# First attention group behind two projections, mask loaded by variants, and weight foldings moved into a split first normalisation

### What is the reference?

```python
x = x + local_attention(group_norm(x))      # 8 heads, each position attends a 5x5 window, outside of the image masked
wy = conv1x1(nonlocal_attention(x))         # 1024 queries, 256 max-pooled keys
wy = (wy - mean(wy)) * rsqrt(var(wy) + 1e-5) * gamma + beta     # mean and variance of a channel over all images
x = x + wy
t = tokens(x)                               # 1024 tokens x 128 channels
n = (t - mean(t)) / sqrt(var(t) + 1e-5)     # over the channels of a token
q, k, v = split(n @ w_qkv)                  # 8 heads of 128
t = t + concat(softmax(causal(q @ k.T * scale)) @ v) @ w_proj + b_proj
# then a mixture of experts, a state-space block, a second mixture of experts, each behind such a normalisation
```

### What was edited?

- First stage: the mask has three variants (first row, middle, last row). The first is loaded and cast to bf16 by itself, behind the constants and on their semaphore; the other two follow. Two instead of four pieces are projected ahead of the first group's scores; the third and fourth are projected behind them, and for the first three groups ACT takes the exponential ahead of the pieces' copies.
- The foldings leave the first stage. Each of the two is cut in two pieces: one piece is made during the last unit of the second stage, one behind it, and two in the normalisation, through banks 0 and 1. Their low parts are made by DVE in the same places, the last two at the start of the causal attention.
- The batch normalisation crosses the end of the second stage, which now comes before its sums. The deviations of the tokens from their mean are made by linear parts: `centre` x X, made ahead of the stage's end, plus (`centre` scaled by the channel's factor) x WY, accumulated in the same bank, plus `centre` x shift as a bias. XO itself is made by POOL beside it.
- The first two of the four pieces made ahead of the causal attention are made at the end of the normalisation, once the first half of xl is there. The idle matmuls (20, 1, 3 and 8) of these two places are gone.

```diff
--- before.py
+++ after.py
@@ -461,7 +463,9 @@
         BEFORE5, BEFORE_A = 2, 4
         HIGH_AT = 16
-        FOLD_AT = (11, 26)
+        MASKS_AT = 11
+        FOLDS = (0, 2, 1, 3)
+        DEV0, VAR0 = 2, 6
         TILES, UNITS = 2 * H2 * 4, 2 * H2
         TURN_LAG = 3
@@ -521,7 +526,7 @@
         def pieces_at(n):
             b, i = divmod(n, NB)
-            now = [(b, m) for m in ({0: (2, 3), 1: (4,), 2: (5,)} if b == 1 else {0: (4,), 1: (5,)}).get(i, ())]
+            now = [(b, m) for m in ({0: (4,), 1: (5,)} if b >= 2 else {0: (2, 3), 1: (4,), 2: (5,)}).get(i, ())]
             ahead = {7: (0, 1)} if b == 0 else {5: (0,), 6: (1,), 7: (2, 3)}
             return now + [(b + 1, m) for m in ahead.get(i, ()) if b + 1 < B]
@@ -554,7 +559,8 @@
             load(0, W_STAGE1)
             for dst, name in W_CONST:
                 sp.dma_start(dst[:], A[name]).then_inc(d_const, 16)
-            sp.dma_start(wmaskf[:], A["wmask"]).then_inc(d_mask, 16)
+            sp.dma_start(wmaskf[:, 0, :], A["wmask"][:, 0, :]).then_inc(d_const, 16)
+            sp.dma_start(wmaskf[:, 1:3, :], A["wmask"][:, 1:3, :]).then_inc(d_mask, 16)
             for b in range(1, B):
                 sp.dma_start(X[:, b * N:(b + 1) * N], A["x"][b]).then_inc(d_x[1], 16)
             def windows(n):
@@ -650,8 +656,6 @@
...
@@ -764,21 +757,25 @@
                 for step in range(2):
                     group_means(0, FIRST, step)
-                for m in range(4):
+                for m in range(2):
                     project(0, m)
-                pe.wait_ge(d_const, 16 * len(W_CONST))
+                pe.wait_ge(d_const, 16 * (len(W_CONST) + 1))
                 pe.wait_ge(wmask_ready, 1)
...
                         transposes(old)
-                    if n in FOLD_AT:
-                        fold(FOLD_AT.index(n))
                     if n < GROUPS:
-                        for b, m in pieces_at(n):
-                            project(b, m)
+                        if n >= LAG0:
+                            for b, m in pieces_at(n):
+                                project(b, m)
+                        if n == 1:
+                            pe.wait_ge(wmask_ready, 2)
                         scores(n)
+                        if n < LAG0:
+                            for b, m in pieces_at(n):
+                                project(b, m)
                     if n == FIRST_UNIT_AT:
                         pe.wait_ge(sub_done, GROUPS)
                         unit_scores(0)
@@ -853,6 +860,10 @@
                         pe.wait_ge(pg_out, 2 * last + u - 1)
                     if u in (4, 5):
                         pe.wait_ge(gT_out, u - 1)
+                    if u == NT:
+                        wait_loaded(pe, 2)
+                        pe.wait_ge(f_exp, 4 * (NT - 1))
+                        fold(0)
                     weighted(u - 1)
                     if u in (1, 2):
                         last_keys(2 * last + u - 1)
@@ -860,7 +871,59 @@
                         outward(u - 1)
                     if u < NT:
                         transposes(u)
-                idle(20, 0)
+                fold(1)
+                pe.wait_ge(f_exp, 4 * NT)
+                pe.wait_ge(centre_ready, 1)
+                for i, x in enumerate(BOTH):
+                    pe.matmul(ps[:, DEV0 + i, :], centre[:], X[:, x], start=True, stop=False)
+                end_stage(pe, k)
+
...
+            def first_norm(k):
+
+                tiles = TT // P
+                pe.wait_ge(w3l_ready, 1)
+                fold(2)
+                pe.wait_ge(centre_ready, 2)
+                for i in range(2):
+                    for part in range(2):
+                        mm = pe.matmul(ps[:, DEV0 + i, part * 2 * P:(part + 1) * 2 * P], centre_s[:], WY[:, 0, part, i, :],
+                                       start=False, stop=(part == 1))
+                        if i == 0 and part == 0:
+                            pe.wait_ge(bn_ready, 1)
+                            pe.matmul(ps[:, 4, 0:1], centre[:], bshift[:], start=True, stop=True).then_inc(shift_mm, 1)
+                    mm.then_inc(mean_mm, 1)
+                for i in range(2):
+                    pe.wait_ge(sq_done, i + 1)
+                    for m in range(tiles):
+                        mm = pe.matmul(ps[:, VAR0 + i, m:m + 1], sq[:, i, m * P:(m + 1) * P], avg[:, 0:1], start=True, stop=True)
+                    mm.then_inc(var_mm, 1)
+                for i in range(2):
+                    pe.wait_ge(rstd_ready, i + 1)
+                    for m in range(tiles):
+                        mm = pe.matmul(ps[:, 4 + i, m * P:(m + 1) * P], rstd[:, i, m:m + 1].broadcast_to([P, P]), ident[:],
+                                       start=True, stop=True)
+                    mm.then_inc(rb_mm, 1)
+                pe.wait_ge(w3l_ready, 2)
+                fold(3)
+                pe.wait_ge(xl_done, 1)
+                for n in range(EARLY_MADE):
+                    make(n)
                 end_stage(pe, k)
             def norm(c, k, src, cols, rms=False, moe=None):
...
@@ -980,8 +1024,9 @@
                         mm.then_inc(pv_mm, 1)
                 made = len(FIRST_MADE)
-                for n in range(made):
+                for n in range(EARLY_MADE, made):
                     make(n)
+                pe.wait_ge(w3l_ready, 4)
                 for s in range(TILES + PV_LAG):
                     if 0 <= s - TURN_LAG < TILES:
                         transposes(s - TURN_LAG)
...
@@ -1453,26 +1493,29 @@
                         pool_keys(NT - 3 + n, 6 + n % 2)
                     if 1 <= n < NT:
                         copy_probT(n)
+                    if n == NT + 1:
+                        low_fold(0)
                     if n >= 2:
...
                 link(ins)
+                end_stage(dve, k)
...
+                dve.tensor_scalar(centre_s[:], centre[:], bscale[:], None, ALU.mult).then_inc(centre_ready, 1)
                 link(dve.tensor_tensor(bshift[:], bmv[:, 0:1], bscale[:], ALU.mult))
                 dve.tensor_tensor(bshift[:], bng[:, 1:2], bshift[:], ALU.subtract).then_inc(bn_ready, 1)
...
+                dve.wait_ge(shift_mm, 1)
+                dve.tensor_copy(cshift[:], ps[:, 4, 0:1]).then_inc(bn_ready, 1)
+                low_fold(1)
+
+            def low_fold(n):
+
+                dve.wait_ge(w3h_ready, n + 1)
+                low(dve, w3l[:, FOLDS[n], :], ps[:, n % 2, :], w3h[:, FOLDS[n], :]).then_inc(w3l_ready, 1)
             def norm(c, k, src, cols, dst, rms=False, moe=None):
                 base, back, done = NORM_TILES[c], NORM_BACK[c], NORM_OUT[c]
@@ -1480,7 +1523,13 @@
                     wait_loaded(dve, MAMBA)
                 for i in range(len(cols)):
                     dve.wait_ge(sq_done, base + i + 1)
-                    dve.tensor_copy(dev[:, i, :], ps[:, i, :])
+                    if c == 0:
+                        dve.tensor_scalar(dev[:, i, :], ps[:, DEV0 + i, :], cshift[:], None, ALU.add)
+                    else:
+                        dve.tensor_copy(dev[:, i, :], ps[:, i, :])
+                    if c == 0 and i == 0:
+                        dve.wait_ge(std_done, 1)
+                        dve.reciprocal(rstd[:, 0, :], nstd[:, 0, :]).then_inc(rstd_ready, 1)
                 if rms:
                     for i in range(len(cols)):
                         dve.wait_ge(rms_std, i + 1)
@@ -1495,22 +1544,30 @@
...
-                    for i in range(len(cols)):
+                    for i in range(c == 0, len(cols)):
                         dve.wait_ge(std_done, base + i + 1)
...
                         dve.wait_ge(rb_mm, back + i + 1)
-                        dve.tensor_tensor(dst[:, x], dev[:, i, :], ps[:, 4 + i, :], ALU.mult).then_inc(xn_done, 1)
+                        if c == 0:
+                            blocks = "p (i x y) -> p i x y"
+                            dve.tensor_tensor(dst[:, x].rearrange("p (i y x) -> p i x y", y=BS, x=P // BS),
+                                              dev[:, i, :].rearrange(blocks, y=BS, x=P // BS),
+                                              ps[:, 4 + i, :].rearrange(blocks, y=BS, x=P // BS), ALU.mult).then_inc(xn_done, 1)
+                        else:
+                            dve.tensor_tensor(dst[:, x], dev[:, i, :], ps[:, 4 + i, :], ALU.mult).then_inc(xn_done, 1)
...
                 wait_loaded(dve, 2)
+                low_fold(2)
+                low_fold(3)
                 def low_piece(n):
@@ -1879,12 +1936,13 @@
                 deviations(0, FIRST)
                 act.activation(warm[:, 1:2], eps5[:], ACT.Exp)
-                act.wait_ge(d_const, 16 * len(W_CONST))
+                act.wait_ge(d_const, 16 * (len(W_CONST) + 1))
                 act.activation(identb[:], ident[:], ACT.Copy).then_inc(identb_ready, 1)
+                act.activation(wmask[:, 0, :], wmaskf[:, 0, :], ACT.Copy).then_inc(wmask_ready, 1)
+                for m in range(2):
```

(95 more changed lines are left out.)

16 lines of the change are left out of this document (2 added, 14 removed).

### What did one profiled run look like?

The page is one execution under the profiler, slowest core; times in us unless marked ns, Lnnn a source line. Parts: engine busy times, 40 slices in busy tenths (PEclk is TensorE's granted clock), DMA queues, the critical chain, the costliest instruction groups (busy, mean ns, idle before and its releaser), DMA issues.

```text
span 567.7 us, 11584 instructions; the slowest of 8 cores (558.8 to 567.7 us)
## 1 busy us (share of the span) xinstructions
PE 527.8 (93%) x4462; PEld 406.3 (72%) x4462; DVE 374.8 (66%) x707; ACT 344.6 (61%) x681; POOL 209.7 (37%) x229
## 2 busy tenths in 40 slices
PE   2789999999999978999999999999999999898897
PEld 2577887787754536788899888886754697675685
DVE  3686756656666544777777666763657489628985
ACT  3366665665555764777676566655656584328785
POOL 3454445444324650232332222335010349006933
PEclk9999999999999998999999999999989999959999
DMA  8932222211200000000000000100550000000300
GB/s 206 298 116 58 58 60 73 62 59 58 62 1 10 2 1 0 1 0 3 1 1 2 1 1 1 47 30 1 148 171 0 1 2 0 2 1 24 125 1 19
DMA packets 12286, 24.23 MB, mean 43 GB/s; under 512 B 4304, under 2 KB 5928, under 8 KB 11848
## 3 DMA queue, kind: packets, MB, share of 16 engines
q1 hardware_dynamic: 12232, 23.49, 13.9%
HBM read 22.95 MB, written 0.28 MB: 41 GB/s over the span
## 4 chain that ended last, share of the span: by engine, by line
PE 75%; DVE 10%; ACT 5%; issue 4%; POOL 2%; PEldq 1%; DMA 1%; PEld 1%; SPq 1%; DVEq 0%; POOLq 0%; ACTq 0%
PE ps L314 11%; PE ps L315 10%; PE ps L316 10%; PE ps L958 6%; PE ps L714 5%; PE ps L691 5%; DVE moe_hl L310 4%; PE ps L726 3%; PE ps L702 3%; PE ps L877 2%; PE ps L660 1%; PEldq L439 1%; PE ps L888 1%; PE ps L819 1%; DMA wmaskf<-in_wmask 1%
## 5 line engine op out<-in xcount | busy, mean ns | idle before, releaser
L2275 POOL TENSOR_SCALAR prob<-prob,rsum 128x128 f32<-128x128 f32 (+3 forms) x64 | 47.8, 747 | 128.4 <-DVE rsum L1536 128.4
L310 DVE TENSOR_TENSOR pTl<-ps,pTh 128x512 fp32r<-128x512 f32 (+2 forms) x96 | 50.3, 551 | 46.2 <-ACT pTh L2038 45.9
L1877 ACT ACTIVATE uT<-ps,gshift,grstd 128x1024 f32<-128x1024 f32 (+1 forms) x32 | 36.9, 1152 | 47.3 <-PE ps L714 47.2
L2206 POOL TENSOR_TENSOR prob<-prob,sum 128x512 f32<-128x512 f32 x32 | 34.3, 1072 | 73.9 <-DVE sum L1389 73.9
L2038 ACT ACTIVATE pTh<-ps 128x512 fp32r<-128x512 f32 (+2 forms) x96 | 43.7, 490 | 24.8 <-PE ps L958 24.4
L2029 ACT ACTIVATE prob<-ps,nmax 128x128 f32<-128x128 f32 (+3 forms) x64 | 47.6, 744 | 8.3 <-DVE nmax L1530 8.1
L310 DVE TENSOR_TENSOR moe_hl<-moe_h,moe_hh 128x512 fp32r<-128x512 f32 x48 | 47.8, 1021 | 7.1 <-ACT moe_hh L2110 5.5
L1371 DVE TENSOR_REDUCE max<-ps 128x8 f32<-128x512 f32 x32 | 22.0, 688 | 43.5 <-PE ps L691 43.4
L1530 DVE TENSOR_REDUCE nmax<-ps 128x1 f32<-128x128 f32 (+3 forms) x64 | 47.9, 748 | 0.2 <-PE ps L948 0.2
L958 PE MATMUL ps<-ident,prob 128*128 128x128 f32 x288 | 43.2, 277 | 0.9 <-POOL prob L2275 0.8
L691 PEld LDWEIGHTS ps<-k,qm 64*64 64x64 f32 x1024 | 32.7, 136 | 10.9 <-issue 10.9
(11 more groups left out here) (337 smaller groups left out, 1378.6 us busy)
## 6 DMA issues: line engine op xcount, KB each, us to landing
xwin<-in_xwin SPq DMA_DIRECT2D x32, 256.0 KB, 2.7
moe_w<-in_moe_w SPq DMA_DIRECT2D x2, 2048.0 KB, 13.3
X<-in_x SPq DMA_DIRECT2D x4, 512.0 KB, 9.1
moe_cb<-rows SPq DMA_DIRECT2D x4, 512.0 KB, 6.1
wqkvT<-in_wqkv SPq DMA_DIRECT2D x1, 1536.0 KB, 13.0
moe_w<-in_moe_w SPq DMA_DIRECT2D x2, 512.0 KB
taps<-in_taps SPq DMA_DIRECT2D x1, 928.0 KB
wmaskf<-in_wmask SPq DMA_DIRECT2D x1, 768.0 KB
```

Of the source, the lines that this page charges most:

```text
L310: return eng.tensor_tensor(dst, whole, high.bitcast(F32), ALU.subtract)
L1877: act.activation(dst.rearrange("p h s q -> p s h q"), src.rearrange("p u (m h q) -> p (u m) h q", h=H0, q=QB), ACT.Identity, bias=gshift[: ...
L2275: pool.tensor_scalar(pr, pr, rsum2[:, s % 4:s % 4 + 1], 1.0, ALU.mult, ALU.mult).then_inc(nm_done, 1)
```

### What were the times without the change?

| | |
|---|---|
| median of 3 runs | 568.18 us (lowest 567.74) |
| profiled execution, its own time | 569.47 us |
| its span on the slowest core (5) | 567.7 us, cores 558.8 to 567.7 |
| busy, whole span | PE 527.8 us (93%), DVE 374.8, ACT 344.6, POOL 209.7 |
| PE busy, 0 to 18 us | 7.71 us of 18.00 |
| PE busy, 18 to 36 us | 15.17 us of 18.00 (DVE 15.97) |
| PE busy, 36 to 160 us | 121.84 us of 124.00 |
| PE busy, 207 to 224 us | 14.79 us of 17.00, granted clock 0.90 |
| PE busy, 224 to 393 us | 166.50 us of 169.00 |

### What happened to the run time?

Change in run time: -1.1%.

The changed kernel takes 561.6 us (median of 4 runs, 561.0 to 562.2), the kernel before 568.2 us beside it (median of 3). In some executions of any kernel here two or more cores are granted 0.94 of TensorE's clock or less on average and the time is some per cent longer (a fourth run of the kernel before took 597.5 us), so such runs are left out of the medians and the ratios, and where few others are left an experiment is read by its stretches ahead of 400 us, where none of the traces shows that clock yet. The ratio is 0.9885, with a 95% interval of 0.9869 to 0.9901: 1.15% faster. The profiled execution took 562.18 us, its slowest core has a span of 560.4 us.

A forecast was written before the change was run, and what follows sets the result against it. The prediction took the chain that sets the end as the bound, with PE setting the first stage's pace. Foldings 3.9, start 2.7 and boundary 3.2 us sum to 9.8 us, from 568.2 to 558.4 us; range 554.5 to 563.5 us.

The forecast's parts named there:

- the foldings: First stage, where PE sets the pace: PE loses both foldings and short stands for banks 6 and 7, 3.9 us gained.
- the one of the boundary: Second stage's end to causal attention: 2.87 - 0.6 + 1.6 + 1.2 - 1.3 - 0.6 = 3.2 us gained.
- the one of the start: First stage's start: first scores at about 14.8 instead of 17.93 us, 2.7 of the 3.1 us gained.
- named as a risk: Normalisation and first 10 us of causal attention at half TensorE clock: 3.2 us not gained, some 6 us lost.
- the causal attention's first two projections: End of the normalisation: they no longer wait 0.69 us for xl's second half and partly overlap it, 1.2 us gained.
- the centring: Batch normalisation: its 3.16 us fall to half, as the X part is made early, 1.6 us gained.
- 1.3 forecast: Second stage's end: half a folding and the X part delay the combining of batch statistics, 1.3 us later.
- DVE's chain starts as much earlier: First stage's start: DVE, nearly always busy from 18 to 36 us, follows the earlier scores; 2.7 of 3.1 us taken.
- The stated risk: First stage's start: DVE's ramp stays where the loads put it, 2.7 us not gained.

### Why was the prediction right, and where it wasn't?

The forecast was 558.4 us, within 554.5 to 563.5; it took 561.6. The direction and the range hold, the size of the gain was given as 9.8 us and is 6.6. The main cause is that the foldings left the first stage, which takes 4.3 us off every core. Of the forecast's three terms this one held, the one of the boundary between the second stage and the causal attention came to three fifths on most cores, and the one of the start to nearly nothing.

**The foldings: the main cause.** Forecast: 3.9 us from PE, which sets the first stage's pace. Measured: 2.15 and 2.15 us, the same on all cores. The matmuls themselves are 1.79 us each; the rest is DVE, whose low parts of 1.24 us held up the group behind. With the foldings alone put back, the ratio to the kernel before was 0.9997 (0.9948 to 1.0046), against 0.9885 (0.9869 to 0.9901) for the changed kernel. Their stretches account for 4.3 us, less the 0.8 us that they cost in the new place on three cores, and 0.7 more on the five whose clock fell there without them.

**What joins them to the boundary.** In the forecast's sum the 20 idle matmuls at the second stage's end (matmuls whose result nobody reads) were worth nothing, and the folding pieces were only a cost; that TensorE might lose its clock there was named as a risk. In fact the pieces do the idle matmuls' work. The split normalisation leaves PE waiting for the batch normalisation's factor; with a folding piece in that wait the granted clock was 1.00 on all 8 cores, in each of five kernels. Without the pieces PE stood 2.2 us there on every core, and the clock fell on five of eight (foldings put back alone) and on four of eight (split normalisation put alone into the kernel before), to 0.69 on the worst over 22 us. That kernel was 0.36% slower than the kernel before (0.04% to 0.67%). So the two changes are worth more together than apart. The Trainium skill, in TensorE: Matmul & The Clock Gate (What's actually happening), says that "the default state is throttled, and activity releases the throttle". This trace agrees: the 16 matmuls of the average took 1.86 us behind the folding piece and 3.21 us on a core whose clock had fallen without it, and seven cores of the 16 kept their clock through the same stand.

**The boundary.** Forecast: 3.2 us. Measured: 1.9 us on a core with a full clock (18.43 to 16.51 us), and 3.6 us on the two cores whose clock had fallen there before, one of them the slowest. The step that failed is that the causal attention's first two projections "no longer wait for the second half of xl, 0.69 us, and partly overlap it: 1.2 us". They brought nothing: with none made early, the stretch from the first multiplication into XN to the first maximum took 7.81 us, and 7.92 with two. DVE is busy there nearly without a break, with the low parts of xl, of two folding pieces and of four projected pieces, and the stage's end waited for PE besides. Without the foldings it isn't shorter than before either (7.41 and 7.40 us). A smaller miss is the centring, which fell by 1.1 us (3.16 to 2.10) and not by 1.6. The rest up to the first square was near: that starts 1.9 us earlier after the last copy of WY, with 1.2 us given back (1.3 forecast), as the batch statistics wait for the stage's end. From the first square on nothing was gained, 11.65 us before and after (11.1 with the foldings put back in the first stage). The two multiplications into XN, which now write in reordered blocks, took 1.99 us from end to end where they took 1.59, a cost that the forecast didn't have.

**The start.** Forecast: 2.7 us. Measured: 0.0 to 0.3 us; with the old start put back, the median core reached the end of the causal attention at the same time within 0.04 us. The step that failed is that DVE's chain starts as much earlier as the first scores do; and the scores themselves came 2.0 us earlier in the middle core, not 3.1. With two projections less, PE had been busy for 4.7 us ahead of them, where it had been for 6.7 to 7.6, and the granted clock rose at 14.2 us on one core and at 18.9 to 20.8 on the others. So on 7 of 8 cores the first scores ran at the lower level of 1.2 GHz (1.97 us against 1.15), as did the two projections that now stand between the first and the second group's scores. The second group's maximum came at 21.16 us, where it had come at 21.17. With matmuls in PE's waits from 5 us on, it came at 19.1 us, and the 2.06 us were still there at the end of the causal attention. The stated risk, that the loads hold DVE back, had the right outcome for another reason. The new start has one gain that the forecast didn't name: with the old one the granted clock fell again between 22 and 36 us on 22 of 24 cores, with the new one on none of 40. In the profiled executions the slowest core reached the end of the causal attention 1.2 us later with the old start.

**The clock late in the kernel.** The middle core gained 9.9 us, which is near the forecast 9.8 by luck: 7.4 of it had come by the end of the causal attention, the rest is clock. The slowest gained 7.3. Along the slowest cores: 1.1 us from the statistics of image 0 to group 9, 4.3 at the foldings, 3.6 at the boundary, and 1.4 us lost again in the first mixture of experts. There, from the first to the last gelu, it is 23.1 us on a core at full clock; the slowest one had half the clock for 3.4 us before (416.1 to 419.5 us, 24.5 us in all) and for 6.8 us after (405.6 to 412.4, 26.0 us in all). Three of eight cores had such a fall there before, all eight after; why is open. The slowest core's statistics of image 0 came 0.6 us later, with a load. Then at about 485 to 505 us three cores had a granted clock of 0.57 and the others 0.91: from the last convolution's silu to the end a core takes 92.8 to 93.3 us with the one and 87.9 to 88.2 with the other. Before, seven cores were of the long kind there (90.8 to 93.0 us), now three are; no run shows why. That moves the middle of the cores and not the time, as long as one is left. The forecast had TensorE at half its clock only as a way to a slower kernel, behind the missing idle matmuls, and its sum is for a clock that stays.

### What carries over to other kernels?

Work that goes off the engine which sets the pace is worth its busy time there and what it makes others wait for; its price in the new place can be below zero, if it fills a wait in which TensorE would lose its clock (on five of eight cores here the boundary took 0.7 us less with the foldings in it than without). Before idle matmuls or real ones are taken out, see which wait they covered; and before work ahead of the first large matmuls is put off, see whether it was what brought the clock up. With eight cores the time followed one with the longest half clock here: read the granted clock of each core, and judge a change by stretches of cores at a full clock first.

### What did the runs show of the hardware?

- Same program, same chip, other core: the 32 matmuls of the first group's scores took 1.15 us on core 0 and 1.97 us on core 1, with starts 0.4 us apart. PE had been busy for 4.5 and 4.7 us ahead of them. At the end of the causal attention core 0 was 2.0 us ahead.
- In the kernel with the old start, the granted clock of core 4 was 0.81 from 420 to 440 us and 1.00 from 380 to 400; the cores 4 and 5 took 568 us and the cores 0 to 2 from 552 to 555.
- A multiplication on DVE that writes 128x512 results in reordered blocks took 1.0 us, the plain one of the kernel before 0.69 us.
- PE's stand of 2.2 us in the split normalisation was the same on 16 cores of two kernels; the granted clock fell behind it on nine of them, for 3.4 us on seven and for 13.6 on two.
